# Whole passes with a stair of slabs at a change of layer, and two quarters of each tile normalised on GpSimd in layer 0

### Which function is being tuned?

```python
x = x + 0.5 * ffn(layernorm(x))    # w = qweight * scales + scaled_zeros  (groups of 128)
x = x + attn(layernorm(x))         # w = weight where its 32x32 block of the mask has an entry > 0
x = x + 0.5 * ffn(layernorm(x))
# x: (4, 2048, 4096) float32; ffn and attn: einsum('bsk,nk->bsn') + bias
```

### What was edited?

- All passes are whole: 24 passes of 16 slabs, none split.
- A change of layer is done tile by tile. The last six slabs of the last pass are walked as a stair: tile 0 takes all six, then the others the first two; tile 1 takes its last four, the others two more; then the last two. The transposes of tiles 0 and 1 for the next layer stand between pairs of these matmuls, those of tiles 2 to 7 between the heads of the next layer (`AVAIL` tells how many slabs of the first pass may be used by then).
- For each tile, ScalarE normalises quarters 0 and 1 and copies three quarters from PSUM; DVE takes the last pass's sum and its statistics, normalises quarters 2 and 3 and copies the fourth. Four row buffers hold the quarters; the fourth lies in the memory of bias and what follows it.
- In layer 0, GpSimd normalises quarters 2 and 3 of each tile, ScalarE 0 and 1 with all four copies. DVE normalises none there. The transposes are woven with heads in the same way.
- The bias is added to R from step 6 of a layer's first pass on and from step 1 of its last, else from step 4.

The core of the diff (removed lines of the functions above are mostly left out, and so are changes of semaphore counts, of `applied` and `copied` and of the stores):

```diff
...
-PASSES = ([(0, og, ALL) for og in range(7)] + [(0, 7, A), (0, 7, B)]
-          + [(1, 0, A), (1, 0, B)] + [(1, og, ALL) for og in range(1, 7)] + [(1, 7, A), (1, 7, B)]
-          + [(2, 0, A), (2, 0, B)] + [(2, og, ALL) for og in range(1, 8)])
-NP = len(PASSES)
+NP = 24
...
+AVAIL = ((0, 1, 2, 3, 5, 6, 7, 8), (0, 0, 4, 5, 6, 7, 8, 8))
+
+
+STAIR = 10
+TR_AT = {18: (0, 0), 22: (0, 1), 26: (0, 2), 30: (0, 3),
+         34: (1, 0), 37: (1, 1), 40: (1, 2), 44: (1, 3)}
+
+TAIL = 12
...
+
+    st3 = ExitStack()
+    xnb3 = st3.enter_context(nc.sbuf_tensor("xnb3", [128, 1024], BF16))
+    st3.close()
     bias = E(nc.sbuf_tensor("bias", [128, 512], F32))
...
+    def row_buf(layer, t, k):
+        return rows[(4 * t + k) % 3] if layer == 0 else (xnb[0], xnb[1], U[1], xnb3)[k]
+
+    def tr_bank(layer, t, k):
+
+        if t == 0:
+            return 0 if layer else 6 + k % 2
+        return t - 1 + k % 2
...
+        deviation(0, 0)
         for t in range(8):
-            ln, n = t // 4, 4 * (t % 4)
-            deviation(ln, (t,))
-            apply(ln, n)
-            apply(ln, n + 1)
-            copy_out(ln, n)
-            apply(ln, n + 3)
-            for k in range(1, 4):
-                copy_out(ln, n + k)
+            apply(0, t, 0)
+            apply(0, t, 1)
+            copy_out(0, t, 0)
+            copy_out(0, t, 1)
+            copy_out(0, t, 2)
+            if t < 7:
+                deviation(0, t + 1)
+            copy_out(0, t, 3)
...
+        for layer in (1, 2):
+            deviation(layer, 0)
+            for t in range(8):
+                apply(layer, t, 0)
+                apply(layer, t, 1)
+                copy_out(layer, t, 0)
+                copy_out(layer, t, 1)
+
+                if 2 <= t < 7:
+                    deviation(layer, t + 1)
+                copy_out(layer, t, 2)
+                if t < 2:
+                    deviation(layer, t + 1)
...
+        def apply(t, k):
+            g.wait_ge(vNmi, t + 1)
+            if 4 * t + k >= 3:
+                g.wait_ge(tTr, 4 * t + k - 2)
+            g.tensor_scalar(row_buf(0, t, k)[:], res(t, 1024 * k, 1024), mv[:, 2 * t:2 * t + 1],
+                            istd[:, t:t + 1], ALU.subtract, ALU.mult).then_inc(gApp, 1)
+
         g.wait_ge(sX[0][1], 16)
         load_sz(0, 0)
-        for s in range(4):
+        for s in range(2):
             load(s)
-        g.wait_ge(sX[1][3], 16)
-        for s in range(4, RING):
-            load(s)
-        for p, (layer, og, tiles) in enumerate(PASSES):
+        for t in range(8):
+            apply(t, 2)
+            apply(t, 3)
+            for s in ((2, 3, 4), (), (5, 6, 7), (), (), (), (), ())[t]:
+                load(s)
+        for p in range(NP):
+            nl, no = (p + 1) // 8, (p + 1) % 8
+
+            b0 = {0: 6, 7: 1}[p % 8] if p % 8 in (0, 7) else 4
...
+                if b0 <= j < b0 + 8:
+                    add_bias(p, j - b0)
...
+        def transposes(layer, t, k):
...
+            if layer and k == min(t, 1):
+                t_.wait_ge(vEv, 64 * layer - 8 + t + 1)
+            if k >= 2:
+                copied(t_, layer, t, k - 2 if layer == 0 or t else k - 1)
+            elif t == 0:
+                if k and layer:
+                    copied(t_, layer, 0, 0)
+            elif k == 0 or t == 1:
+                copied(t_, layer, t - 1, 3)
+            applied(t_, layer, t, k)
...
-            for t in tiles:
-                if j == 0 and p:
...
+            for t in range(8):
+                if s % 16 == 0:
+                    t_.wait_ge(vEv, s // 2 - 8 + t + 1)
                 ins = pair(s, t)
...
+        def tail(p, t):
+
+            slab_ready(t_, 16 * p + 15)
+            for j in range(TAIL, 16):
+                ins = pair(16 * p + j, t)
+                if t == 7 and j < 15:
+                    ins.then_inc(tSlab, 1)
+
+        def stair(layer):
+
+            n = 0
+            for u in range(3):
+                for t in range(u, 8):
+
+                    for j in range(STAIR + 2 * u, 16 if t == u else STAIR + 2 * u + 2):
+                        if n in TR_AT:
+                            transposes(layer + 1, *TR_AT[n])
+                        s = 128 * layer + 112 + j
+                        if t == u:
+                            slab_ready(t_, s)
+                        ins = pair(s, t)
+                        n += 1
+                        if t == 7 and j < 15:
+                            ins.then_inc(tSlab, 1)
+
+        def head(layer, j, t, first, fresh):
+
+            if first:
+
+                copied(t_, layer, t, 3)
+                copied(t_, layer, min(t + 1, 7), 2)
+            if fresh:
+                slab_ready(t_, 128 * layer + j)
+            return pair(128 * layer + j, t)
+
+        for layer in range(3):
+            avail = AVAIL[min(layer, 1)]
+            for t in range(2 if layer else 0, 8):
+
+                new = [(j, t - 2) for j in range(avail[t] if t >= 2 else 0)]
+                new += [(j, u) for j in range(avail[t - 1], avail[t]) for u in range(t - 2)]
+                for k in range(4):
+                    transposes(layer, t, k)
+                    for j, u in new[len(new) * k // 4:len(new) * (k + 1) // 4]:
+                        head(layer, j, u, j == 0, u == t - 2)
+            for j in range(RING):
+                for t in (6, 7):
+                    ins = head(layer, j, t, j == 0, t == 6)
                 ins.then_inc(tSlab, 1)
-
+            for s in range(128 * layer + RING, 128 * layer + 112 + (STAIR if layer < 2 else TAIL)):
+                slab(s)
+            if layer < 2:
+                stair(layer)
...
+        def change(layer):
+
+            p = 8 * layer - 1
+            add(p, 0)
+            pass_stats(p, 0)
+            aggregate(layer, 0)
+            for t in range(8):
+                if t:
+                    copy_out(layer, t - 1, 3)
+                scales(layer, t)
+                apply(layer, t, 2)
+                apply(layer, t, 3)
+                if t == 0:
+                    prep(128 * layer)
+                    prep(128 * layer + 1)
+                if t < 7:
+                    add(p, t + 1)
+                    pass_stats(p, t + 1)
+                    aggregate(layer, t + 1)
+                for j in ((), (2, 3), (4,), (5,), (6,), (7,), (), ())[t]:
+                    prep(128 * layer + j)
+            copy_out(layer, 7, 3)
...
         v.memset(epsc[:], EPS).then_inc(vEps, 1)
         for t in range(8):
             for c in range(8):
                 x_stats(t, c)
-                if t and c == 3:
-                    apply(t - 1, 2)
-            aggregate(t // 4, (t,))
+            aggregate(0, t)
             if t:
-                for s in range(READY[t - 1], READY[t]):
+                for s in range(AVAIL[0][t - 1], AVAIL[0][t]):
                     prep(s)
-            scales(t // 4, (t,))
-        apply(7, 2)
-        for s in range(RING, 16 + LA):
-            prep(s)
-        adds(0)
+            scales(0, t)
...
+        for p in range(NP):
+            layer, og = p // 8, p % 8
...
-            for j in range(LA, 16 + LA):
+            for j in range(RING if og == 0 else LA, 16):
                 prep(16 * p + j)
...
+                if og and layer < 2 and j - LA < 8:
+                    pass_stats(p - 1, j - LA)
...
+            if og == 7 and layer < 2:
+                change(layer + 1)
+            else:
+                for j in range(16, 16 + LA):
+                    prep(16 * p + j)
+                for t in range(8):
+                    add(p, t)
...
```

More of the change, by code:

```diff
@@ L160, in slab_ready, with applied, transposed, copied @@
         eng.wait_ge(vPrep, s + 1)
[L162 to L180, removed]
-        else:
[L182 to L190, removed]
-        else:
[L192 to L196, removed]
+    def row_buf(layer, t, k):
[4 more added lines that the diff above has]
+        return t - 1 + k % 2
+    def applied(eng, layer, t, k):
+        if k < 2:
+            eng.wait_ge(aApp, 16 * layer + 2 * t + k + 1)
+        elif layer == 0:
+            eng.wait_ge(gApp, 2 * t + k - 1)
+        else:
+            eng.wait_ge(vApp, 16 * (layer - 1) + 2 * t + k - 1)
+    def transposed(eng, layer, t, k):
+        eng.wait_ge(tTr, 32 * layer + 4 * t + k + 1)
+    def copied(eng, layer, t, k):
+        if layer == 0:
+            eng.wait_ge(aXT, 4 * t + k + 1)
+        elif k == 3:
+            eng.wait_ge(vXT, 8 * (layer - 1) + t + 1)
+        else:
+            eng.wait_ge(aXT, 32 + 24 * (layer - 1) + 3 * t + k + 1)
+    def copy_src_dst(layer, t, k):
+        b = tr_bank(layer, t, k)
         return xnT[:, D * t + 1024 * k:D * t + 1024 * (k + 1)], psT[:, 1024 * b:1024 * (b + 1)]
@@ L206, in sync_prog @@
                             ).then_inc(sX[t][c], 16)
-        for p, (layer, og, tiles) in enumerate(PASSES):
+        for p in range(NP):
+            layer, og = p // 8, p % 8
             if p:
```

(189 more changed lines are left out.)

108 lines of the change are left out of this document (16 added, 92 removed).

### Where does the old version spend its time?

One profiled execution on the slowest core, in us unless ns is written; L12 is line 12 of the kernel. 1 busy time (PEld: TensorE's weight loads), 2 busy tenths in 40 slices (PEclk: granted clock), 3 DMA queues, 4 the chain that ended last, 5 costly groups with the idle time before them and its releaser, 6 DMA issues.

```text
span 1489.7 us, 20171 instructions; the slowest of 8 cores (1478.8 to 1489.7 us)
## 1 busy us (share of the span) xinstructions
PE 1398.2 (94%) x6775; PEld 655.6 (44%) x6912; DVE 998.5 (67%) x1274; ACT 170.5 (11%) x166; POOL 528.8 (35%) x678
## 2 busy tenths in 40 slices
PE   2769999999999899999999999988899999999999
PEld 1434444444444355444444444444444444444444
DVE  6838687888888976545546545657886666666765
ACT  4740000000000165000000000036500000000000
POOL 1023433433434333343243243433334424424422
PEclk9889999999999899999999999999999999999999
DMA  9722344544544377755555555783452443443442
GB/s 276 247 71 85 92 129 140 164 139 142 166 141 127 118 119 108 123 83 78 85 83 74 85 85 78 104 133 110 142 156 83 140 145 96 131 148 103 117 141 78
DMA packets 95428, 181.33 MB, mean 122 GB/s; under 512 B 10720, under 2 KB 11872, under 8 KB 95328
## 3 DMA queue, kind: packets, MB, share of 16 engines
q0 software_dynamic: 66816, 121.66, 37.8%
q1 hardware_dynamic: 14688, 33.20, 7.2%
q10 hardware_dynamic: 13824, 25.17, 5.3%
HBM read 171.47 MB, written 16.91 MB: 126 GB/s over the span
## 4 chain that ended last, share of the span: by engine, by line
PE 84%; DVE 5%; issue 5%; DMA 3%; ACT 2%; SPq 0%; DVEq 0%; ACTq 0%; POOLq 0%
PE ps L384 82%; DVE ring L478 3%; PE psT L375 3%; DMA R<-x_in 2%; ACT xnb L263 1%; DMA ring<-wl 1%; DVE R L492 1%; ACT xnT L269 1%; DVE stats L498 1%; DVE ring L481 1%; SPq L204 0%; DVE R L490 0%; DVE mv L513 0%; DMA ring<-ql 0%; DVE xnT L539 0%
## 5 line engine op out<-in xcount | busy, mean ns | idle before, releaser
L384 PE MATMUL ps<-ring,xnT 128*128 128x512 bf16 x6007 | 1350.1, 383 | 20.1 <-DVE ring L481 8.0
L384 PEld LDWEIGHTS ps<-ring,xnT 128*128 128x128 bf16 x6144 | 603.3, 99 | 740.8 <-issue 44.0
L320 POOL DMA_DIRECT2D ring<-ql x288 | 158.4, 551 | 611.4 <-PE ps L384 579.8
L481 DVE TENSOR_TENSOR ring<-ring,U 128x1024 bf16<-128x1024 bf16 x288 | 301.1, 1045 | 30.3 <-DVE ring L478 0.5
L478 DVE TENSOR_TENSOR ring<-ring,U 128x1024 bf16<-128x1024 bf16 x288 | 236.1, 820 | 112.7 <-DMA ring<-ql 112.4
L472 DVE TENSOR_TENSOR ring<-ring,U 128x1024 bf16<-128x1024 bf16 x160 | 170.3, 1073 | 160.5 <-DMA ring<-wl 160.4
L333 POOL TENSOR_TENSOR R<-R,bias 128x512 f32<-128x512 f32 x192 | 248.5, 1295 | 8.0 <-POOL bias L328 4.3
L320 POOL DMA_DIRECT2D ring<-wl x160 | 87.5, 547 | 307.7 <-PE ps L384 303.6
L492 DVE SCALAR_TENSOR_TENSOR R<-ps,R 128x512 f32<-128x512 f32 x128 | 79.1, 682 | 84.1 <-PE ps L384 84.1
L498 DVE BATCH_NORM_STATS2 stats<-R 128x6 f32<-128x512 f32 x192 | 127.4, 684 | 11.4 <-DMA R<-x_in 11.3
L375 PE MATMUL psT<-idn_sb,xnb 128*128 128x128 bf16 x688 | 58.4, 236 | 60.4 <-ACT xnb L263 49.1
(11 more groups left out here) (14 smaller groups left out, 32.3 us busy)
## 6 DMA issues: line engine op xcount, KB each, us to landing
ring<-ql POOLq DMA_DIRECT2D x288, 256.0 KB, 2.7
ring<-wl POOLq DMA_DIRECT2D x160, 256.0 KB, 4.2
R<-x_in SPq DMA_DIRECT2D x32, 512.0 KB, 21.0
mb<-mask ACTq DMA_DIRECT2D x64, 256.0 KB, 2.9
y<-R SPq DMA_DIRECT2D x32, 256.0 KB, 2.6
y<-R ACTq DMA_DIRECT2D x32, 256.0 KB, 2.8
bias<-fb SPq DMA_DIRECT2D x18, 256.0 KB, 4.3
U<-szl POOLq DMA_DIRECT2D x16, 256.0 KB, 4.1
```

The costliest lines, as they stand in the source:

```text
L320: g.dma_start(out=ring[s % RING][:], in_=src[16 * og + s % 16]).then_inc(sW[s % RING], 16)
L384: ins = t_.matmul(ps[:, 512 * t:512 * (t + 1)], xnT[:, D * t + 128 * kt:D * t + 128 * (kt + 1)], ring[s % RING][:, 512 * kk:512 * (kk + 1) ...
L481: v.tensor_tensor(w3, w3, bass.AP(U[og % 2], 512, [[1024, 128], [0, 2], [1, 512]]), ALU.add).then_inc(vPrep, 1)
```

### What were the times without the change?

| | before |
|---|---|
| time, median of 3 runs | 1493.19 us (1492.98 to 1493.4) |
| profiled execution: time, span of its slowest core | 1491.31 us, 1489.7 us |
| spans of the 8 cores | 1478.8 to 1489.7 us |
| TensorE (PE) busy | 1398.2 us, 94% |
| VectorE (DVE), ScalarE (ACT), GpSimd (POOL) busy | 998.5, 170.5, 528.8 us |
| slabs: loads of ql and of wl | 288 and 160 |
| ScalarE's quarter (128x1024), DVE's copy, ScalarE's copy to xnT: mean | 1239, 688, 1010 ns |
| DVE prep of a quantised slab (two operations), of a masked one: mean | 820 + 1045 ns, 1073 ns |

### Did it help?

Faster: a run takes 1.3% less time than it did.

The kernel became faster by 1.3%: the ratio of its time to the time before is 0.9867 (95% interval 0.9844 to 0.9891), that is about 20 us. Its undisturbed runs took 1472.34 and 1473.56 us against a median of 1493.09 us; the median of 1487.09 us over all its runs includes runs in which one die was slowed down, and these are left out of the ratio.

The account below looks back on a forecast made before the run. The prediction took TensorE to bound the kernel: 1493 us less 16 at the start and 26 at the layer changes gives 1451, plus 4 for seams 1455 us, range 1438 to 1474.

Parts of the forecast that it names:

- TensorE bounds the kernel: Whole kernel: 464 weight loads per steady 100 us; TensorE loses 67 us at the start, 24 and 22 at layer changes.
- The start gains 16 us: Start, 0 to 112 us: eight GpSimd cycles of about 7.5 us end near 77 us, taking 16 us off.
- The refill behind the start: Ring refill stalling TensorE up to 112 us: 7 us of woven heads left after the start cover most of it.
- The strongest way to a slower end: Start: GpSimd quarters of 7 us or more make 15 us cycles, ending near 145 us; about 1500 us total.
- Each change of layer loses 10 us: Two layer changes: 10 us lost at each in place of 24 and 22, so 26 us off.
- 4 us for seams: Seams the prediction could not see: 4 us added to the sum of 1451 us, giving 1455 us.
- The stair gives TensorE work: Layer changes: tiles are normalised as their last pass ends, while the stair gives TensorE about 18 us of work.

Follow-up runs that it names:

- two kernels that keep the changed start: Changed kernel with layer 1's slabs 8 to 15 read from 1-byte weights, ratio 0.9833; changed kernel with VectorE's scales before its copy, ratio 0.9742.

### Why was the prediction right in direction and twice too large?

The forecast was 1455 us, 38 us below the time before; measured were 20 us, by the ratio 0.9867. The main cause of the gain: 11 us less were lost at the start, through the new order of TensorE's, ScalarE's and the refill's work and not through GpSimd, and 9 us less at the two changes of layer, through the stair. Of these 20 us at most some 12, an estimate, are work that no longer ran at the lower granted clock. The other half of the forecast went into a serial chain that the new order of VectorE makes, into GpSimd's longer quarters, and into a burst of loads.

- **TensorE bounds the kernel, and it loses its time at the start and at the two changes of layer.** Right. All of the 20 us came from there (lost time 66.3 to 55.3, 23.3 to 20.6 and 22.2 to 16.1 us), and the steady stretches lost 0.4 to 0.7 us each before and after. The prediction left the clock out: the lost time held slow matmuls beside the waits. As TensorE waited less, the mean granted clock rose from 0.90 to 0.98 in the first 120 us, and TensorE's busy time at 1.2 GHz fell from 39.4 to 15.0 us in the three stages together.
- **The start gains 16 us, as GpSimd takes two quarters of each tile at an estimated 3.1 us.** The size was off, and GpSimd was no help. The estimate scaled a 512-column operation of 1.55 us by two; the quarter took 3.8 us. Two of them, the second at 4.2 us, and 0.93 us of transposing made a cycle of 8.9 us for a tile, not 7.5. GpSimd's last quarter ended at 87 us on core 0 and 89 us on core 1, not 77 us, and the start gained 11 us. With the quarters given back to ScalarE and VectorE, all else as changed, the start lost 50.7 us, against 53.1 and 53.5 us in two kernels that keep the changed start and ran on the same chip, and 55.3 us in the changed kernel itself. So GpSimd's part gains nothing and costs about 2.5 us, hardly more than the 2.2 us by which the same start differs between kernels. The new order alone gains 15.6 us against the 66.3 us of before, some 13 to 14 us if what the same start lost less in the later runs is taken off. With one quarter left on GpSimd and one on VectorE (0.80 us) the start lost 50.0 us.
- **What in the order does it.** With the quarters given back, ScalarE taking a tile's deviation behind its last copy, as before the change, put 6.0 us back. The rest, up to 9.6 us, is left for the heads woven between the transposes and for the earlier refill; these two were not taken apart.
- **The refill behind the start is covered by the last heads.** Right: two waits of 2.96 and 2.35 us for the ring on core 0 are gone, the matmuls follow the last transposes without a break, and no core waits for the ring there.
- **The strongest way to a slower end, GpSimd at 7 us a quarter beside VectorE.** It did not come: its quarters took 3.78 us, some 4.1 to 4.3 us.
- **Each change of layer loses 10 us, since VectorE and ScalarE need 6.2 us a tile against 4 to 7 us of TensorE's work.** This is the step that failed: 20.6 and 16.1 us were lost. It set the engines' work side by side, as if they ran at the same time. In the trace they run one behind the other: VectorE stood ahead of the next tile's scales with the copy of the last tile's fourth quarter, and that copy waits for TensorE's last transpose. This chain takes 2.65 us from a tile's last transpose to the next one's first. It does not leave TensorE bare for all of that time: heads cover part, and TensorE waited up to 2.3 us a tile, in all 10.8 us at the first change and 11.8 us at the second. A later tile took 7.2 to 8.9 us. With those two VectorE calls swapped and nothing else, the changes lost 10.1 and 6.9 us in place of 20.6 and 16.1 us, and the kernel took 1450.88 us, 18.6 us less by the ratios (0.9742 and 0.9867): the forecast's 10 us were what the work allows, but not what the order allowed.
- **4 us for seams.** Near on the mean of the cores (4.9 us), too little on the slowest core, which sets the time (8.9 us). The prediction counted the refill at the start but not the one at the first change of layer, where every core asks for eight slabs of 4-byte weights, at 562 to 566 us of its own span. TensorE waited 7.5 to 8.9 us there on cores 1, 2 and 6, which were the three longest. With these eight slabs read from 1-byte weights the first change lost 4.8 us less. It is not the whole of the wait: on two cores 4.3 us remained, and what held those loads was not tried. With the two VectorE calls swapped the wait was still there, up to 7.9 us; swap and small reads were not tried together.
- **The stair gives TensorE work while the first tiles are normalised.** Right, and it carries the gain at the changes: with whole passes but without the stair, they lost 35.5 and 28.4 us, more than the 23.3 and 22.2 us of the half passes, and the kernel took 1498.65 us, 0.6% more than the kernel before beside it.

### What carries over to other kernels?

Before you add up what engines have to do for a tile, write down the order in which one in-order engine takes its calls, and look for a call that waits for the stage that its next call should start: here one swap of two calls was worth nearly as much as the whole change (18.6 us and 20 us). An operation moved to another engine is priced by a run of its own, not by scaling a shorter one, and tested by moving it back alone. Read the granted clock beside the waits, for a wait may cost more than its own length. Where a buffer ring is emptied at a seam, count the burst that refills it, on the core that is served last.

### What did the runs show of the hardware?

- GpSimd took 3.8 us for a 128x1024 tensor_scalar from float32 to bf16 with two per-partition scalars; VectorE took 0.80 us for the same. The 512-column operation in place on GpSimd took 1.5 us, less than half. The Trainium skill, page "GPSIMD Engine Reference", section "4.1 Engine selection", calls GpSimd roughly line-rate for elementwise operations with one input. The trace does not agree for this one, which has two per-partition scalars and a change of type beside its one input: 3.8 us against 0.80 us, and the measurement decides.
- A burst of eight loads served the cores unevenly: on cores 0, 4, 5 and 7, which issued the first load of the refill at 561.7 to 562.1 us of their own spans, it landed after 5.5 to 6.7 us; on cores 1, 2 and 6, which issued it at 563.6 to 566.0 us, after 12.0 to 13.4 us.
- TensorE's granted clock fell while TensorE waited. On core 1 it was 1.00 from 565 to 570 us and fell to its lower level (1.2 GHz) during the wait that ended at 578.5 us; from 580 to 585 us it was 0.57 and the window held 15 matmuls, from 585 to 590 us 1.00 and 25 matmuls.
